# A post-norm transformer on eight cores: the mean squares by row and by column of token made apart, and one of them in the place of filler products

## The chip, the cores and the metric

The kernel runs on one Trainium2 chip, on all 8 of its cores at once. Each core takes 8 of the 64 images and computes them from the pixels to the last layer; the cores don't exchange anything. The time is in device microseconds (us), that of the slowest core. A core has a tensor engine (PE; its weight loads are shown as PEld), a vector engine (DVE), a scalar engine (ACT), POOL, and SP, which here only issues the DMAs.

## The reference, cut to what matters

An image becomes 5 tokens of 256 features (four from local windows and one class token). Eight layers follow, each of which is added to its input and normalised:

```python
def _layernorm(x, axis=-1, eps=1e-05):
    m = jnp.mean(x, axis=axis, keepdims=True)
    v = jnp.var(x, axis=axis, keepdims=True)
    return (x - m) / jnp.sqrt(v + eps)

h = _L0_tok_ref(pixel_values, ...)            # (64, 5, 256)
h = _layernorm(h + _L0_attn_ref(h, ...))      # z 1: state space; then the experts use h
h = _layernorm(h + _L0_ffn_ref(h, ...))       # z 2: top 2 of 8 experts; then attention 1
h = _layernorm(h + _L1_attn_ref(h, ...))      # z 3: attention 1; then the ternary layer
h = _layernorm(h + _L1_ffn_ref(h, ...))       # z 4: ternary weights, x rounded by its row's maximum
h = _layernorm(h + _L2_attn_ref(h, ...))      # z 5: attention 2; then the coupling layer
h = _layernorm(h + _L2_ffn_ref(h, ...))       # z 6: coupling net, 3 cycles; then attention 3
h = _layernorm(h + _L3_attn_ref(h, ...))      # z 7: gated linear attention; then the last layer
h = _layernorm(h + _L3_ffn_ref(h, ...))       # 256 -> 1024 -> 1024 -> 1024 -> 256
```

## The kernel before, in words

A core holds its 40 tokens with the features on the partitions: `z` is 128 x (2 x 40), two tiles of features side by side. The weights that write a layer's output are made to have a mean of zero first, so that the sum `z` of a layer has no mean left to take away, and the norm between two layers is `z` times 1/sqrt(mean square + eps). The scaling is put off: the next layer's first products take the unscaled `z`, and the root is multiplied in afterwards, while the products run.

The root is wanted in two shapes. Where a product's result has the features on the partitions and the tokens along the columns (attention 1, coupling, attention 3, and `z` itself), it is wanted along the columns, the same on every partition: `rstd`, 128 x 40. Where the result has the tokens on the partitions (the experts, attention 2, the last layer, the ternary layer's row maxima), it is wanted by row: `root_tok`, 128 x 1. Tokens stand there on partitions 0 to 39 and again on 64 to 103, for two groups of columns.

- ACT squares `z` into `sq` (`norm`, L1667, with the square at L1670).
- PE's `squares` (L438) makes both mean squares in one bank: by row with four products of 128 x 64 by 128 x 1 (L443, 8 instructions, as an f32 product is two), then along the columns with two products of a constant 1/256 by `sq`, 120 columns each (through `wide`, L433, 4 instructions). Only the last of them signals `msq`.
- ACT's `inverse_root` (L1661) takes the logarithm (L1663) and the exponential (L1665) of all 41 columns and signals `rstd`.
- DVE's `norm` (L1035) multiplies `z` by `rstd` into `h`, for the residual of the layer after.

This happens seven times, with `squares(0, 5)` to `squares(6, 7)` placed by hand among the first products of a layer. Nothing plans the order: each engine's program is written out, one function per layer, and runs in that order; engines meet at semaphores. `keep_warm(n, bank)` (L390) puts n products of 128 x 512 bf16 of zeros, which nobody reads, into PE's program at places where PE waits for others.

Around the norms stand: in the experts the gate's product and `up(0)` (L650); at their end `acc_s` (L1777), `centred_sum` (L446) and the residual (L1041); in attention 1 three `narrow` products (L699) and `layer` q1; in the ternary layer two transposes (L740), the row maximum, the scales (L1374 to L1380) and their spreading (L747); in attention 2 q2 and k2; in coupling the first product c1 and its neighbours; in attention 3 gk1 and q3; in the last layer `outer` (L949) with the silu of ACT (L1878) and the table load ahead of it, `hidden` (L968), and at the end products that turn `h[1]` (L1006), onto which L1021 adds the last layer.

SP issues all loads in order. The weights of attention 3 go into the buffer of the state space's weights, and so are issued only after z 1 (L1956). ACT takes the mean out of one of them (`wo3_centred`, L1676 to L1686) in attention 1, ahead of the square of z 3 in its program.

## Time and profile before

| | |
|---|---|
| median of 3 runs | 176.23 us (176.07 to 176.33) |
| profiled execution | 176.09 us |
| span, slowest core | 174.2 us (cores: 173.9 to 174.2) |
| busy, PE / PEld / DVE / ACT | 167.1 / 112.0 / 77.1 / 61.4 us |
| filler products, L393 | 134, 36.9 us busy |
| share of the chain that ended last | PE 86%, DVE 4%, DMA 4%, ACT 2% |
| granted TensorE clock, by core | 0.994 to 1.000 |
| DMA | 36.8 MB; nearly all of it before 115 us |

The span is from a core's first to its last instruction; about 1.9 us of the execution lie around it. PE's busy time holds the fillers, and a stretch in which PE is busy with them is one in which it waits. Starts below are us from the start of the core's own span.

### The profile page before, as it was taken

To read this page: it belongs to the slowest core of one execution; us is meant where nothing else is said; L and a number is where in the kernel's file an instruction comes from. 1 tells how busy PE (TensorE), PEld (TensorE's weight loads), DVE (VectorE), ACT (ScalarE), POOL (GpSimd) and SP (SyncE) were. 2 spreads that over 40 slices of the span, in tenths; PEclk is the share of its full clock that TensorE was granted. 3 is DMA by queue.
4 is the path that set the end of the run, shared out by engine and by line. 5 is a ranking of instruction groups with operands and counts; after the bars stand their busy time and mean duration, and the time that the engine had idled before them with its cause. 6 is when DMAs were issued, how large, how long until landed. Compare 5 with 4: busy or idle time off the path is not lost.

```text
span 174.2 us, 3057 instructions; the slowest of 8 cores (173.9 to 174.2 us)
## 1 busy us (share of the span) xinstructions
PE 167.1 (96%) x1236; PEld 112.0 (64%) x1236; DVE 77.1 (44%) x258; ACT 61.4 (35%) x153; POOL 4.6 (3%) x19
## 2 busy tenths in 40 slices
PE   6999999999999999999999999999999999999981
PEld 2667798888667744466656563687669867466640
DVE  0056673434896175330563346043564932522132
ACT  2046214387420161352073233143243724500041
POOL 6000000000000000000000200000000000000000
PEclk9999999999999999999999999999999999999998
DMA  5999999999999989999999999810000000000000
GB/s 141 226 316 315 348 342 351 347 332 325 347 350 353 354 283 334 345 328 339 351 330 351 334 332 295 315 45 0 0 0 4 0 0 0 0 6 0 0 4 9
DMA packets 3716, 36.81 MB, mean 211 GB/s; under 512 B 558, under 2 KB 726, under 8 KB 1782
## 3 DMA queue, kind: packets, MB, share of 16 engines
q1 hardware_dynamic: 3702, 36.61, 63.1%
q8 instruction: 10, 0.16, 0.4%
q14 instruction: 4, 0.03, 0.1%
HBM read 36.57 MB, written 0.04 MB: 210 GB/s over the span
## 4 chain that ended last, share of the span: by engine, by line
PE 86%; DVE 4%; DMA 4%; ACT 2%; issue 2%; SPq 1%; DVEq 0%
PE bank L393 16%; PE bank L411 9%; PE bank L978 8%; PE bank L433 6%; PE bank L657 6%; DMA WL<-in_first 4%; PE bank L673 3%; PE bank L596 3%; PE bank L602 2%; PE bank L508 2%; PE bank L398 2%; PE bank L473 1%; PE bank L426 1%; PE bank L1014 1%; PE bank L458 1%
## 5 line engine op out<-in xcount | busy, mean ns | idle before, releaser
L393 PE MATMUL bank<-filler 128*128 128x512 bf16 x134 | 36.9, 393 | 1.3 <-POOL filler L1897 1.3
L393 PEld LDWEIGHTS bank<-filler 128*128 128x128 bf16 x134 | 12.7, 108 | 12.3 <-issue 3.3
L1659 ACT ACT_TABLE_LOAD x12 | 15.4, 1283 | 0.9 <-PEq L2080 0.7
L978 PE MATMUL bank<-BIG,SCR 128*64 128x256 f32 x128 | 14.9, 383 | 0.0
L978 PEld LDWEIGHTS bank<-BIG,SCR 128*64 128x64 f32 x128 | 8.7, 137 | 4.7 <-issue 0.7
L657 PE MATMUL bank<-BIG,Z 128*64 128x384 f32 x64 | 10.9, 489 | 0.0
L657 PEld LDWEIGHTS bank<-BIG,Z 128*64 128x64 f32 x64 | 4.4, 137 | 5.1 <-issue 4.8
L1885 ACT ACTIVATE SCR<-SCR 128x256 f32<-128x256 f32 (+1 forms) x5 | 1.8, 372 | 13.9 <-DVE SCR L1600 11.4
L411 PE MATMUL bank<-WF,TOK 128*128 128x128 f32 x48 | 6.5, 281 | 0.1
L1670 ACT ACTIVATE SQ<-Z 128x80 f32<-128x80 f32 x6 | 1.6, 271 | 14.1 <-DVE Z L1258 6.8
L411 PEld LDWEIGHTS bank<-WF,TOK 128*128 128x128 f32 x48 | 5.8, 191 | 1.1 <-DVE WF L1159 0.6
L473 PE MATMUL bank<-WL 128*128 128x288 f32 (+1 forms) x20 | 6.3, 459 | 0.2 <-DMA WL<-in_first 0.2
L1663 ACT ACTIVATE ST<-bank,SM 128x41 f32<-128x41 f32 (+1 forms) x8 | 2.4, 294 | 10.0 <-PE bank L433 9.4
L673 PE MATMUL bank<-BIG,SCR 128*64 128x256 f32 x48 | 5.8, 385 | 0.0
L411 PE MATMUL bank<-Z,MAM 128*128 128x128 f32 x48 | 5.8, 277 | 0.0
L602 PEld LDWEIGHTS bank<-WF,SCR 128*128 128x128 f32 x40 | 5.1, 191 | 1.1 <-issue 0.7
L473 PEld LDWEIGHTS bank<-WL 128*128 128x128 f32 (+1 forms) x20 | 4.0, 216 | 2.7 <-DMA WL<-in_first 1.7
L1041 DVE TENSOR_TENSOR Z<-bank,H 128x80 f32<-128x80 f32 x4 | 1.0, 242 | 10.5 <-PE bank L450 7.1
L411 PEld LDWEIGHTS bank<-Z,MAM 128*128 128x128 f32 x48 | 5.5, 192 | 0.1
L602 PE MATMUL bank<-WF,SCR 128*128 128x8 f32 x40 | 5.0, 251 | 0.0
L433 PE MATMUL bank<-SQ,SM 128*128 128x120 f32 x28 | 4.9, 298 | 0.0
L596 PE MATMUL bank<-padded_d,steps 64*128 64x256 f32 x36 | 4.8, 399 | 0.0
(375 smaller groups left out, 284.2 us busy)
## 6 DMA issues: line engine op xcount, KB each, us to landing
BIG<-in_w_exp SPq DMA_DIRECT2D x4, 2304.0 KB, 35.0
BIG<-in_w_fh SPq DMA_DIRECT2D x3, 2304.0 KB, 25.9
WL<-in_w_l SPq DMA_DIRECT2D x1, 4096.0 KB, 57.0
MAM<-in_w_l SPq DMA_DIRECT2D x1, 2192.0 KB, 28.1
MAM<-in_w_mam SPq DMA_DIRECT2D x1, 2176.0 KB, 19.6
TOK<-in_w_f SPq DMA_DIRECT2D x1, 2048.0 KB, 39.1
WF<-in_w_f SPq DMA_DIRECT2D x1, 1729.0 KB, 22.0
TOK<-in_w_tok SPq DMA_DIRECT2D x1, 1536.0 KB, 14.4
```

Source lines behind the costliest of these rows:

```text
L393: pe.matmul(BANK[bank], filler[:, 0:P], filler[:, :], start=True, stop=True)
L398: ins = pe.matmul(out, w[:, k, m * P:(m + 1) * P], x[:, k], start=(k == 0), stop=(k == kt - 1))
L411: ins = pe.matmul(out, w[:, k, (at + i) * P:(at + i + 1) * P], over(x[:, k], times), start=(k == 0 and not onto), stop=(k == CT - 1), skip ...
L433: ins = pe.matmul(out[rows], w(k), over(x(k), times), start=(k == 0 and not onto), stop=(k == kt - 1), skip_group_check=onto)
L473: ins = pe.matmul(BANK[m][:, 0:NP], conv_in[0:r, k, m * P:(m + 1) * P], conv_in[0:r, k, C:], start=(k == 0), stop=(k == KCT - 1))
L508: ins = pe.matmul(BANK[4 + m][:, 0:NP], w["la_wkv"][:, k, m * P:(m + 1) * P], pen[:, k], start=(k == 0), stop=(k == CT - 1))
L596: ins = pe.matmul(BANK[bank + half][:, side * HALF_DI:(side + 1) * HALF_DI], at_step[r, t], x[r], start=True, stop=True)
L602: ins = pe.matmul(tokens(BANK[1][:, m * N:(m + 1) * N])[:, :, t], hs[t][:, m * P:(m + 1) * P], tokens(c_own)[:, :, t], start=True, stop=True)
L657: ins = pe.matmul(BANK[bank][g * G:(g + 1) * G, 0:HID], x[k], w[2 * j + g][name][:, k], start=(k == 0), stop=(k == CT - 1))
L673: ins = pe.matmul(BANK[7][g * G:(g + 1) * G, 0:C], gT[j % 2][:, i, g * G:(g + 1) * G], w[2 * j + g]["W2"][:, i], start=(j == 0 and i == 0) ...
L978: ins = pe.matmul(BANK[bank + chunk][og * G:(og + 1) * G, 0:C], a[:, j, g], wh[name][:, 4 * g + j, at:at + C], start=(n == 0), stop=(n == 7))
L1659: act.preload_act_table_set(name)
```

## The change

- `squares` makes the mean square along the columns alone and signals `msq`; the new `squares_by_row` makes the one by row alone and signals `msq_row`. On ACT `norm` becomes `squared`, `roots` (40 columns, signals `rstd`) and `roots_by_row` (one column, signals `root`).
- By row alone, where the columns' root isn't used: the last layer. Along the columns alone: attention 1, coupling, attention 3. Both, apart: the experts (by row at the start, along the columns after the last `down`, in the place of three fillers), the ternary layer (by row first, then along the columns; three fillers fewer), attention 2 (by row at the start, along the columns after v2, in the place of three of four fillers).
- In attention 1 `squares(1, 1)` moves ahead of the second and third narrow product (two fillers fewer after q1); in coupling and attention 3 it moves between the two products of the first tile (`between` in `wide`).
- DVE's `norm(0)` moves to the end of the experts, `norm(3)` to behind pT_0; `norm(6)` goes. For the last residual PE transposes `z` between the two hidden layers, DVE scales it by row into `otok`, and one product with the identity puts it into the bank, in the place of the two products of L1006.

The core of the diff (indentation cut; left out: two lists that give the signals `z_turned` and `z_rooted` their places):

```diff
--- before
+++ after
@@ -426,10 +426,12 @@
 
-    def wide(bank, w, x, kt, signal=None, at=0, apart=N, rows=slice(0, P), onto=False):
+    def wide(bank, w, x, kt, signal=None, at=0, apart=N, rows=slice(0, P), onto=False, between=None):
...
         for k in range(kt):
+            if k == 1 and between:
+                between()
@@ -438,10 +440,15 @@
         pe.wait_ge(*S.given("sq", i + 1))
+        wide(BANK[bank], lambda k: inv256, lambda k: sq[:, k], CT, "msq", apart=G)
+
+    def squares_by_row(i, bank):
+
+        pe.wait_ge(*S.given("sq", i + 1))
...
             for g in range(2):
-                pe.matmul(BANK[bank][g * G:(g + 1) * G, N:N + 1], sqp[:, k], sm("inv256"), start=(k == 0), stop=(k == CT - 1))
-        wide(BANK[bank], lambda k: inv256, lambda k: sq[:, k], CT, "msq", apart=G)
+                ins = pe.matmul(BANK[bank][g * G:(g + 1) * G, N:N + 1], sqp[:, k], sm("inv256"), start=(k == 0), stop=(k == CT - 1))
+        ins.then_inc(S["msq_row"], 1)
@@ -645,7 +652,7 @@
         two_groups(BANK[6], x, wr, CT, NE, at=(0, 0)).then_inc(S["gate"], 1)
-        squares(0, 5)
+        squares_by_row(0, 5)
@@ -686,7 +693,7 @@
 
-        keep_warm(3, 6)
+        squares(0, 5)
@@ -703,11 +710,11 @@
         narrow(BANK[2][0:HD1, 0:N], 0)
+        squares(1, 1)
...
         narrow(BANK[2][0:HD1, 2 * N:3 * N], 2).then_inc(S["kv1_in"], 1)
-        squares(1, 1)
         layer(BANK[3], w["wq"], z, N, "q1")
-        keep_warm(4, 0)
+        keep_warm(2, 0)
@@ -739,9 +746,10 @@
         ins.then_inc(S["x_tok"], 1)
+        squares_by_row(2, 7)
...
         average(BANK[0][:, 0:1], bias_in, "bias_mean")
-        keep_warm(6, 3)
+        keep_warm(3, 3)
@@ -770,7 +778,7 @@
             if k == 0:
-                squares(3, 1)
+                squares_by_row(3, 1)
@@ -803,7 +811,8 @@
         ins.then_inc(S["v2"], 1)
-        keep_warm(4, 0)
+        squares(3, 6)
+        keep_warm(1, 0)
@@ -843,8 +852,8 @@
         pe.wait_ge(*S.given("z", 5))
-        wide(BANK[2], lambda k: w["cn1"][:, k, 0:P], lambda k: z[:, k], CT, apart=2 * N)
-        squares(4, 1)
+        wide(BANK[2], lambda k: w["cn1"][:, k, 0:P], lambda k: z[:, k], CT, apart=2 * N,
+             between=lambda: squares(4, 1))
@@ -899,8 +908,8 @@
         pe.wait_ge(*S.given("z", 6))
-        wide(BANK[2], lambda k: w["gk1"][:, k], lambda k: z[:, k], CT, "gk1", rows=slice(0, RANK))
-        squares(5, 1)
+        wide(BANK[2], lambda k: w["gk1"][:, k], lambda k: z[:, k], CT, "gk1", rows=slice(0, RANK),
+             between=lambda: squares(5, 1))
@@ -954,7 +963,7 @@
         outer("w1", 2, 0, 0)
-        squares(6, 7)
+        squares_by_row(6, 7)
@@ -999,12 +1008,13 @@
         hidden(0, "h1", 2, f1g, "f1g", "fx_0")
+        for m in range(CT):
+            ins = pe.transpose(BANK[5][0:N, m * P:(m + 1) * P], z[:, m], ident)
+        ins.then_inc(S["z_turned"], 1)
...
 
-        pe.wait_ge(*S.given("h", 7))
-        for m in range(CT):
-            pe.matmul(BANK[5][0:N, m * P:(m + 1) * P], h[1][:, m], ident, start=(m == 0), stop=(m == CT - 1),
-                      skip_group_check=True)
+        pe.wait_ge(*S.given("z_rooted"))
+        pe.matmul(BANK[5][0:N, 0:C], ident[0:N, 0:N], otok, start=True, stop=False, skip_group_check=True)
@@ -1259,7 +1269,7 @@
         dve.wait_ge(*S.given("gate"))
-        dve.wait_ge(*S.given("rstd", 1))
+        dve.wait_ge(*S.given("root", 1))
@@ -1288,7 +1298,6 @@
         dve.wait_ge(*did.latest())
-        norm(0, h[1])
@@ -1319,6 +1328,8 @@
         turned(PAIRS - 1)
+        norm(0, h[1])
+        dve.wait_ge(*did.latest())
@@ -1370,7 +1381,7 @@
         dve.wait_ge(*did.latest())
-        dve.wait_ge(*S.given("rstd", 3))
+        dve.wait_ge(*S.given("root", 2))
@@ -1401,10 +1412,9 @@
             dve.wait_ge(*S.given("k2", half + 1))
-            dve.wait_ge(*S.given("rstd", 4))
+            dve.wait_ge(*S.given("root", 3))
...
                 .then_inc(*did(f"k2r_{half}"))
-        norm(3, h[0])
@@ -1426,9 +1436,11 @@
         copy(pT[:, 0:2], tiles(BANK[4], P)).then_inc(*did("pT_0"))
+        norm(3, h[0])
...
         copy(o2.rearrange("p (d half) n -> p half d n", half=2)[:, 0, :, 0:N], tiles(BANK[0], N, 4)).then_inc(*did("o2c"))
+        dve.wait_ge(*did.latest())
@@ -1624,13 +1636,15 @@
         turned(0, 1)
-        norm(6, h[1])
...
                 turned(i + 1, 1)
+                dve.wait_ge(*S.given("z_turned"))
+                dve.wait_ge(*S.given("root", 4))
+                ts(otok, BANK[5][0:N, 0:C], root_tok[0:N], None, ALU.mult).then_inc(*did("z_rooted"))
@@ -1664,12 +1678,19 @@
 
-    def norm(i, bank, square=True):
-        if square:
-            act.wait_ge(*S.given("z", i + 1))
-            act_fn(sq, z, ACT.Square).then_inc(*did("sq"))
+    def squared(i):
+        act.wait_ge(*S.given("z", i + 1))
+        act_fn(sq, z, ACT.Square).then_inc(*did("sq"))
+
+    def roots(i, bank):
+
         act.wait_ge(*S.given("msq", i + 1))
-        inverse_root(root_all, ln_all, BANK[bank][:, 0:N + 1], "rstd")
+        inverse_root(rstd, ln_all[:, 0:N], BANK[bank][:, 0:N], "rstd")
+
+    def roots_by_row(i, bank):
+
+        act.wait_ge(*S.given("msq_row", i + 1))
+        inverse_root(root_tok, ln_all[:, N:N + 1], BANK[bank][:, N:N + 1], "root")
@@ -1759,7 +1780,8 @@
             exponential(t)
-        norm(0, 5)
+        squared(0)
+        roots_by_row(0, 5)
@@ -1775,14 +1797,18 @@
         act_fn(acc_s, BANK[7][:, 0:C], ACT.Identity, accum_out=row_sum[:, 0:1]).then_inc(*did("moe_acc"))
-        norm(1, 1)
+        roots(0, 5)
+        squared(1)
+        roots(1, 1)
...
         less_mean(weight(MAM, W_L3, "wo"), 4, 0, "wo3_centred")
-        norm(2, 1)
+        squared(2)
+        roots_by_row(1, 7)
+        roots(2, 1)
@@ -1792,11 +1818,12 @@
         act_fn(inv_s, BANK[4][:, 0:N], ACT.Copy, scale=sm("l1_scale")).then_inc(*did("inv_copied"))
-        norm(3, 1)
+        squared(3)
+        roots_by_row(2, 1)
...
         act.wait_ge(*S.given("q2"))
-        act.wait_ge(*S.given("rstd", 4))
+        act.wait_ge(*S.given("root", 3))
@@ -1805,6 +1832,7 @@
         act_fn(v2, BANK[7], ACT.Copy, scale=root_tok).then_inc(*did("v2c"))
+        roots(3, 6)
@@ -1813,7 +1841,8 @@
         act_fn(acc2, BANK[5][:, 0:C], ACT.Identity, accum_out=row_sum[:, 0:1]).then_inc(*did("acc2"))
-        norm(4, 1)
+        squared(4)
+        roots(4, 1)
@@ -1845,7 +1874,7 @@
         table("natural_log_exp_and_others")
-        norm(5, 1, square=False)
+        roots(5, 1)
@@ -1866,12 +1895,13 @@
         inverse_root(rs3, osq, tiles(BANK[4], N, 4), "o3_rstd")
-        norm(6, 7)
+        squared(6)
+        roots_by_row(3, 7)
...
         act.wait_ge(*S.given("f1x"))
-        act.wait_ge(*S.given("rstd", 7))
+        act.wait_ge(*S.given("root", 4))
```

## Rows read from the trace of the kernel before

**Rows 1.** The view of cores: first to last instruction, granted TensorE clock.

```profile
core 0: 173.9 us, clock 0.995
...
core 3: 174.2 us, clock 0.994
```

**Rows 2.** The chain of waits, core 2: start, duration (us), engine and line.

```profile
59.86 0.27 PE bank L443 x8
60.13 0.64 PE bank L433 x4
...
78.93 0.75 PE bank L393 x3
...
93.01 0.30 PE bank L740 x2
...
114.74 0.33 PE bank L443 x8
...
118.01 0.25 PE bank L857 x2
...
166.37 0.32 PE bank L1006 x3
```

**Rows 3.** Timeline, core 2, 79 to 83 us: start, duration, engine; [idle before <-releaser].

```profile
79.26 0.19 ACT L1777 ACTIVATION_READ_ACCUMULATOR SCR<-bank 128x1 f32 x1
...
80.40 0.24 DVE L1041 TENSOR_TENSOR Z<-bank,H 128x80 f32<-128x80 f32 x1 [3.62 <-PE bank L450]
...
82.38 0.30 ACT L1663 ACTIVATE ST<-bank,SM 128x41 f32<-128x41 f32 x1 [1.43 <-PE bank L433]
...
82.71 0.24 ACT L1665 ACTIVATE ST<-ST 128x41 f32<-128x41 f32 x1
...
83.05 0.27 DVE L1329 TENSOR_TENSOR SCR<-bank,ST 16x120 f32<-16x120 f32 x1 [2.41 <-ACT ST L1665]
```

**Rows 4.** DMA issues of core 3, then core 6: KB, us from issue to landing.

```profile
MAM<-in_w_l SPq DMA_DIRECT2D x1, 2192.0 KB, 29.4
...
MAM<-in_w_l SPq DMA_DIRECT2D x1, 2192.0 KB, 27.0
```

**Rows 5.** Timeline of ACT around 89 us: core 3 (two rows), then core 0.

```profile
89.08 0.42 ACT L1676 ACTIVATE MAM<-MAM 128x256 f32<-128x256 f32 x1 [0.59 <-DMA MAM<-in_w_l]
...
92.81 0.27 ACT L1670 ACTIVATE SQ<-Z 128x80 f32<-128x80 f32 x1
...
89.05 0.42 ACT L1676 ACTIVATE MAM<-MAM 128x256 f32<-128x256 f32 x1 [1.09 <-DMA MAM<-in_w_l]
...
92.63 0.25 ACT L1670 ACTIVATE SQ<-Z 128x80 f32<-128x80 f32 x1
```

**Rows 6.** Timeline, core 2, the ternary layer: the weight load behind the scales.

```profile
95.86 0.52 PEld L747 LDWEIGHTS bank<-SM,SCR 40*128 40x128 f32 x4 [0.42 <-DVE SCR L1380]
```

**Rows 7.** Timeline, core 2, the second attention: idle time ahead of two copies.

```profile
108.49 0.38 ACT L1809 ACTIVATE SCR<-bank 128x256 f32<-128x256 f32 x1 [0.87 <-PE bank L811]
...
109.83 0.33 DVE L1431 COPY SCR<-bank 128x160 f32<-128x160 f32 x1 [1.15 <-PE bank L827]
```

**Rows 8.** Timeline, core 2, the third attention: the gate's second product.

```profile
131.88 0.52 PEld L433 LDWEIGHTS bank<-SCR,MAM 16*128 16x128 f32 x4 [0.24 <-DVE SCR L1521]
```

**Rows 9.** Timeline, core 2, the last feed-forward layer.

```profile
146.94 1.28 ACT L1659 ACT_TABLE_LOAD   x1
...
149.15 0.14 PEld L947 LDWEIGHTS bank<-SM,SCR 128*128 128x128 f32 x1 [0.55 <-DVE SCR L1615]
...
163.31 0.42 DVE L1600 TENSOR_TENSOR SCR<-bank,BIG 128x256 f32<-128x256 f32 x1 [2.33 <-PE bank L978]
...
171.57 0.20 ACT L1665 ACTIVATE SCR<-SCR 40x1 f32<-40x1 f32 x1
```

**Rows 10.** Windows, core 2: length, busy (PE, PEld, DVE, ACT, POOL), PEclk, DMA, GB/s.

```profile
101.20:104.90 3.70, 3.70 (x60) 2.76 (x56) 1.87 (x5) 1.25 (x2) 0.00 (x0) 1.00 0.99 324
...
170.60:172.10 1.50, 0.00 (x0) 0.00 (x0) 0.87 (x3) 0.50 (x2) 0.00 (x0) 1.00 0.00 0
```

More of the change, by code:

```diff
@@ L119 @@
     "pe_attention3": "gk1 q3 gk2 k3 v3 g3 s3*4 ms3 wo3",
-    "pe_last_ffn": "w1_0 w2_0 w1_1 f_turned_0_0_0 w2_1 f_turned_0_0_1 f_turned_0_1 h1_0 f_turned_1_0 h1_1 f_turned_1_1 h2_0 f_turned_2_0 h2_1 f_turned_2_1_0 f_turned_2_1_1 w3 z_out",
+    "pe_last_ffn": "w1_0 w2_0 w1_1 f_turned_0_0_0 w2_1 f_turned_0_0_1 f_turned_0_1 h1_0 f_turned_1_0 h1_1 z_turned f_turned_1_1 h2_0 f_turned_2_0 h2_1 f_turned_2_1_0 f_turned_2_1_1 w3 z_out",
     "dve_tokenizer": "cls_z pe_1 red pe_var red_var pec*2 redn cls_xc kq*2 la_shift*2 cls_n aggT lo lo_var lon gqm gs_shift "
@@ L129 @@
     "dve_attention3": "gk1c q3c g_diff pr3 g3_scaled o3 o3n",
-    "dve_last_ffn": "f1x f1g_0*2 f1x_1 fT_0_0*2 f1g_1 fT_0_1 h1_scaled_0 fT_1_0 h1_scaled_1 fT_1_1 h2_scaled_0 fT_2_0 h2_scaled_1*2 fT_2_1*2 acc3 out_var out_ready",
+    "dve_last_ffn": "f1x f1g_0*2 f1x_1 fT_0_0*2 f1g_1 fT_0_1 h1_scaled_0 fT_1_0 h1_scaled_1 fT_1_1 z_rooted h2_scaled_0 fT_2_0 h2_scaled_1*2 fT_2_1*2 acc3 out_var out_ready",
     "act_tokenizer": "pe_0 pe_sq_0 pe_sq_1 pe_mean2 red_sq pe_rstd red_rstd pen*2 cls_sq q_copied la_exp*2 cls_rstd lo_sq lo_mean2 "
```

## Prediction

> **What bounds the kernel now.** I read the page's head and its view of cores first [rows 1]: the span is 174.2 us, cores differ by 0.3 us, and the granted clock is about 1. The profiled execution took 176.09 us, so 1.9 us lie around the span. I forecast against that execution; it is 0.14 us under the median of 176.23, and I make nothing of that.
>
> Next the chain of waits [rows 2]. From the first layers to the end it is almost all PE, which says little, because PE fills its waits with fillers. What counts is who releases PE after each norm, and that is read from the timelines. Between two layers the path is: `z`, square, row products (8 instructions, 0.27 to 0.33 us), column products (4 instructions, 0.63 to 0.65 us at all seven norms), logarithm, exponential, first use. The row products stand ahead of the column products, and the logarithm waits for both.
>
> Last I read ACT's timelines of several cores around 89 us, as a load lands there [rows 4, 5]. That turned out to decide the slowest core.
>
> **Experts, their end, attention 1.** At the start only the row root is wanted. The four column instructions (0.64) go, `up(0)` starts that much earlier, and PE then runs on without a break to the last `down`: -0.64 [rows 2]. The gate's path on DVE gets its root as much earlier, so it is not late.
>
> At the end of the experts the column products (0.64) take the place of three fillers (0.75, from 78.93 [rows 2]). ACT reads the accumulator until 79.45, and `centred_sum` waits for that before and after, so PE loses nothing. But the residual, at 80.40 before, now waits for roots too: column products from 78.93 to 79.57, logarithm at 79.6, then the 0.67 from logarithm to first DVE use (82.38 to 83.05), then DVE's norm of 0.24 and a step of 0.05: 80.56 [rows 3]. That is +0.16. From below it is 0 (the roots hide behind `centred_sum`), from above +0.4 (another semaphore step at each of four engines); I take +0.16.
>
> In attention 1 the columns' root no longer stands behind two narrow products and the row products. `z` is done at 80.64, the square takes 0.27 and ends at 80.95 [rows 3, 5], about as one narrow product does; with a step of 0.07, the column products and 0.04 the logarithm starts at 81.70 instead of 82.38: -0.68. Sum to here: -1.16, if nothing else is late.
>
> **The load that is late next.** ACT takes the mean out of the attention 3 weights before it may square z 3. On core 3 this work started at 89.08, when the DMA landed, 29.4 us after its issue, and on core 0 at 89.05, after 1.09 us of waiting [rows 4, 5]. It takes 3.58 us (89.05 to the square at 92.63 on core 0). The issue follows z 1, which doesn't move. So core 3's square can come at 89.08 + 3.58 = 92.66 instead of 92.81: it keeps 0.15 of the 1.16. Core 0 keeps nothing, but it is 0.3 us shorter. Core 6's load took 27.0 us and leaves it nearly all. The slowest core is then core 3, and the terms above are worth 0.15 to it, whatever the +0.16 turns out to be.
>
> **Ternary.** The row products now signal by themselves, so the scales wait 0.63 us less (the column products); one-column ACT work is a little shorter (exponential 0.20 against 0.24 [rows 9, 3]), 0 to 0.05. The weight load behind the scales was released by DVE, not by PE's queue [rows 6]. PE's queue in front of it loses three fillers, some 0.7 us, while its other work stays, so it would allow that much. DVE's norm needs the column root, which ACT makes right after: it comes as the last scale is done, at no cost; should it be late, it is by less than one ACT step (0.3). I take -0.65.
>
> **Attention 2.** Four column instructions go from between the halves of q2, whose products are a chain without a break: -0.63. They come back behind v2, where four fillers stood and DVE's softmax is awaited; with the one filler kept they are about as long as those four (0.64 + 0.25 against 4 x 0.25). ACT's two root steps (0.55) fall in the 0.87 us of idle time ahead of its copy, DVE's norm (0.24) in 1.15 us [rows 7]. Without that cover they would cost up to 0.6.
>
> **Coupling.** The column products move ahead, so the root is 0.64 us earlier, but after it PE is queue-bound: its products run without a break through 118.01, and the first gelu is done before PE asks for it [rows 2]. Only the row products leave this queue: -0.33 (0.27 at their cheapest [rows 2]; 0.64 if the root led).
>
> By a rule of the Trainium skill (TensorE: Matmul & The Clock Gate, "Wait — 56ns, not 53.3ns?"), start to start never drops below about 25 ns however few the columns. As an estimate from that page the eight instructions would be worth 0.20 here and the whole gain 0.13 less; the trace shows 34 to 41 ns each, and it decides.
>
> **Attention 3.** The root comes 0.61 us earlier (row products and half of gk1 behind it). The next weight load had waited 0.24 us for DVE [rows 8], so PE's queue, shorter by 0.33, allows 0.33 + 0.24 = 0.57. I take -0.55, with 0.33 as the small end and 0.61 as the large one.
>
> **Last layer.** Start: the column products go, and the table load ahead of silu, which is on the path, starts 0.64 to 0.69 us earlier; the product behind it was released by DVE, with PE idle for 0.55 us before it [rows 9]. I take -0.69. End: two transposes join PE's unbroken stream, +0.30 [rows 2]. One product with the identity (two instructions of 256 columns, as many columns as a filler's 512 at 0.25) replaces 0.32: -0.07 [rows 2]. Together +0.23; from below it is -0.07 (the transposes fit behind a weight load), from above +0.6 (each new product at 0.3). DVE's scaling of 40 x 256 (0.42, as L1600 takes from a bank; even twice that) falls in L1600's wait of 2.33 us and costs nothing [rows 9].
>
> **Sum, core 3:** -0.15 - 0.65 - 0.63 - 0.33 - 0.55 - 0.69 + 0.23 = -2.77 us. 176.09 - 2.77 = 173.3 us.
>
> **Rivals.**
>
> *No late load.* If the attention 3 weights land before about 88.0 on all cores, all of -1.16 counts: 176.09 - 2.77 + 0.15 - 1.16 = 172.3. For it: core 6's 27.0 us; landing times differ by 2.4 us between cores in one execution. Against it: the slowest of eight counts, and two cores had waited already.
>
> *Half of it.* Each norm gains only its row products or its narrow remainder, because another engine was just as late: 0.3 instead of 0.63 to 0.69 in ternary, attention 2 and the last layer (1.07 less), 0.33 instead of 0.55 in attention 3: 174.6. Or the load lands 1 us later, as the hidden weights behind it are issued 0.64 us earlier: every us after 89.1 is a us, 174.3. Against the first: the releasers named above are DVE and PE themselves, with idle time in front [rows 6, 8, 9].
>
> *Nothing.* The change doesn't do what it says: the norms were hidden already, and only fillers change places. Against it: PE's weight loads stand idle for the roots. About 176.1.
>
> *Slower: the clock.* Eleven fillers go, and core 3's PE will stand idle for about 1 us before the ternary row products, since z 3 is ready at 91.7 and its square comes at 92.7. If the granted clock fell to 1.2 GHz there, a stretch of attention 2 such as 101.2 to 104.9, busy for all of its 3.7 us at full clock [rows 10], would take twice as long: 176.09 - 2.77 + 3.7 = 177.0. It decides from 2.8 us of such work on. Against it: at the end PE did nothing for 1.5 us at a granted clock of 1.00 [rows 10], and everything around the new gap is dense. The skill's page on TensorE ("Part 1: The HAM clock gate") has it that the throttled state is the default and activity releases it, which is why fillers can be worth their place; the trace shows no fall after a gap of this length.
>
> **How the numbers follow.** Forecast, 173.3 (172.9 to 173.8): 0.52. No late load, 172.3 (172.0 to 172.8): 0.21. Half of it, 174 to 175.2: 0.18. Nothing: 0.04. Slower: 0.05. From 172.1 to 174.6 holds all of the first, nearly all of the second and more than half of the third, 0.83. A measurement of this kernel can't tell 0.2% (0.35 us) from no change: faster 0.92, same 0.04, slower 0.04.
>
> **What would show it.** At all norms the logarithm follows `z` by 0.6 us less. On the slowest core ACT waits for the DMA of the attention 3 weights, PE stands idle before the ternary row products, and the stretch from z 1 to the square of z 3 hardly shrinks, while on the core with the earliest landing it shrinks by about 1.1. z 4 to z 5 shrinks by 0.6, z 5 to z 6 by 0.33, z 6 to z 7 by 0.55, the last layer by 0.5. I am wrong if the landing doesn't hold the slowest core, if the z-to-z stretches shrink by row products only, or if the granted clock falls behind the gap.

## The result and the profile after

The changed kernel takes 175.73 us (median of 6, 173.34 to 177.93); the kernel before 176.45 (6, 176.07 to 177.7). The ratio is 0.987 (95% interval 0.983 to 0.992). Ratios, here and below, leave out disturbed executions (a whole die at a lower clock, or over 1.5% above the fastest of the kernel), which here are the three of 176.6 and more, each with one core at a lower clock; the median counts them. So the sign was forecast, but the median stands outside the range of 172.1 to 174.6; of the three executions that the ratio counts, one lies inside it, at 173.34, and two just above, at 174.71 and 174.86.

The view of cores of the profiled execution (176.7 us) shows why [rows 1]:

```profile
core 0: 170.4 us, clock 0.998
...
core 4: 171.4 us, clock 1.000
core 5: 174.9 us, clock 0.975
```

Seven cores have spans of 170.4 to 171.4, where before had 173.9 to 174.2. Core 4 has the span of the forecast (173.3 less the 1.9 us around the span is 171.4), in part by luck, as the section on the prediction shows. Core 5 is 3.5 us behind core 4, with a lower clock. In four of the other five executions it is core 3, 6, 3 and 1, with clocks of 0.975, 0.976, 0.990 and 0.990; in the one of 173.34 no clock is below 0.993.

**Where the cores that kept their clock gained.** DVE's timeline has one row for every `z`, the input of a norm. Core 0 of after, then core 2 of before, each with DVE's last operation:

```profile
58.42 0.24 DVE L1268 TENSOR_TENSOR Z<-bank,H 128x80 f32<-128x80 f32 x1 [1.77 <-PE bank L644]
...
79.09 0.24 DVE L1051 TENSOR_TENSOR Z<-bank,H 128x80 f32<-128x80 f32 x1
...
90.82 0.24 DVE L1051 TENSOR_TENSOR Z<-bank,H 128x80 f32<-128x80 f32 x1 [1.31 <-PE bank L411]
...
95.37 0.24 DVE L1408 TENSOR_TENSOR Z<-SCR 128x80 f32<-128x80 f32 x1
...
110.57 0.24 DVE L1051 TENSOR_TENSOR Z<-bank,H 128x80 f32<-128x80 f32 x1 [3.59 <-PE bank L457]
...
125.23 0.24 DVE L1524 TENSOR_TENSOR Z<-SCR 128x80 f32<-128x80 f32 x1
...
140.53 0.24 DVE L1051 TENSOR_TENSOR Z<-bank,H 128x80 f32<-128x80 f32 x1 [2.07 <-PE bank L398]
...
167.92 0.54 DVE L1662 TENSOR_SCALAR SCR<-bank,SCR 40x256 f32<-40x256 f32 x1 [0.60 <-ACT SCR L1679]
```

```profile
59.13 0.24 DVE L1258 TENSOR_TENSOR Z<-bank,H 128x80 f32<-128x80 f32 x1 [1.77 <-PE bank L637]
...
92.61 0.24 DVE L1041 TENSOR_TENSOR Z<-bank,H 128x80 f32<-128x80 f32 x1 [1.31 <-PE bank L411]
...
97.80 0.24 DVE L1397 TENSOR_TENSOR Z<-SCR 128x80 f32<-128x80 f32 x1
...
113.67 0.24 DVE L1041 TENSOR_TENSOR Z<-bank,H 128x80 f32<-128x80 f32 x1 [3.52 <-PE bank L450]
...
129.01 0.24 DVE L1512 TENSOR_TENSOR Z<-SCR 128x80 f32<-128x80 f32 x1
...
144.46 0.24 DVE L1041 TENSOR_TENSOR Z<-bank,H 128x80 f32<-128x80 f32 x1 [2.07 <-PE bank L398]
...
171.81 0.54 DVE L1648 TENSOR_SCALAR SCR<-bank,SCR 40x256 f32<-40x256 f32 x1 [0.60 <-ACT SCR L1665]
```

With z 2 of before at 80.40 [rows 3], the starts subtract to (us):

| stretch | before | after | change | forecast |
|---|---|---|---|---|
| z 1 to z 2, experts | 21.27 | 20.67 | -0.60 | -0.48 |
| z 2 to z 3, attention 1 | 12.21 | 11.73 | -0.48 | -0.68 |
| z 3 to z 4, ternary | 5.19 | 4.55 | -0.64 | -0.65 |
| z 4 to z 5, attention 2 | 15.87 | 15.20 | -0.67 | -0.63 |
| z 5 to z 6, coupling | 15.34 | 14.66 | -0.68 | -0.33 |
| z 6 to z 7, attention 3 | 15.45 | 15.30 | -0.15 | -0.55 |
| z 7 to the end | 27.35 | 27.39 | +0.04 | -0.46 |
| sum, no late load | | | -3.18 | -3.78 |

z 1 itself, which the change doesn't touch, comes at 58.36 to 59.13 on the cores of after and at 58.52 to 59.13 on those of before. So spans of single cores differ by up to 0.8 us for that alone, and the stretches are the better measure.

**What core 5 lost.** The DMA landing of the attention 3 weights, cores 0 and 5 (KB, us from issue to landing) [rows 4]:

```profile
MAM<-in_w_l SPq DMA_DIRECT2D x1, 2192.0 KB, 27.6
...
MAM<-in_w_l SPq DMA_DIRECT2D x1, 2192.0 KB, 29.9
```

ACT's timeline of core 5 [rows 5]:

```profile
88.88 0.42 ACT L1697 ACTIVATE MAM<-MAM 128x256 f32<-128x256 f32 x1 [2.15 <-DMA MAM<-in_w_l]
...
92.47 0.25 ACT L1683 ACTIVATE SQ<-Z 128x80 f32<-128x80 f32 x1
```

ACT waits 2.15 us for the landing, and the square of z 3 comes 3.59 us after it (3.58 forecast). On core 0 the weights are there and the square is at 91.10. PE, next in line, in its weight loads' timeline (cores 4 and 5, the ternary row products):

```profile
92.50 0.31 PEld L450 LDWEIGHTS bank<-SM,SQ 128*64 128x64 f32 x8 [1.06 <-ACT SQ L1683]
...
92.78 0.31 PEld L450 LDWEIGHTS bank<-SM,SQ 128*64 128x64 f32 x8 [1.59 <-ACT SQ L1683]
```

And the windows of core 5 behind that gap (columns as in [rows 10]):

```profile
92.50:93.50 1.00, 0.72 (x11) 0.70 (x12) 0.00 (x0) 0.49 (x3) 0.00 (x0) 1.00 0.98 350
...
94.50:101.00 6.50, 6.50 (x23) 2.62 (x23) 1.70 (x12) 1.12 (x4) 0.99 (x2) 0.50 0.98 327
101.00:102.00 1.00, 1.00 (x14) 0.50 (x12) 0.00 (x0) 0.36 (x2) 0.00 (x0) 0.92 0.99 313
```

The granted clock is still 1.00 right behind the gap, then 0.50 (1.2 GHz) from 94.5 to 101, in ternary and attention 2, and 1.00 again from 102. Core 4 idled 1.06 us and kept its clock. What the fall costs is read from z 3, z 4 and z 5 of core 5:

```profile
90.78 0.24 DVE L1051 TENSOR_TENSOR Z<-bank,H 128x80 f32<-128x80 f32 x1 [1.31 <-PE bank L411]
...
98.26 0.24 DVE L1408 TENSOR_TENSOR Z<-SCR 128x80 f32<-128x80 f32 x1
...
115.09 0.24 DVE L1051 TENSOR_TENSOR Z<-bank,H 128x80 f32<-128x80 f32 x1 [3.59 <-PE bank L457]
```

The two stretches are 7.48 and 16.83, where core 0 has 4.55 and 15.20: 4.56 us more. The longer wait is 1.38 of it (1.59 against the 0.21 of core 0), and the clock the other 3.2. On core 4 the first stretch is 5.40, longer by 0.85, which is its wait alone (1.06 less 0.21).

So two theories were left to test: the late load opens the gap that costs the clock; or the changed kernel simply has too few fillers, wherever its loads land.

### The profile page after: what moved, and what is told of

Same layout as the page of the kernel before. It is cut to its first block, busy times and chain, and to the rows that moved or that the text cites. A ratio compares the mean times of both kernels' runs of the same rounds, so it can differ in the third digit from the quotient of the medians.

```text
span 174.9 us, 2987 instructions; the slowest of 8 cores (170.4 to 174.9 us)
## 1 busy us (share of the span) xinstructions
PE 166.4 (95%) x1197; PEld 110.5 (63%) x1197; DVE 77.4 (44%) x258; ACT 62.7 (36%) x159; POOL 4.6 (3%) x19
## 4 chain that ended last, share of the span: by engine, by line
PE 71%; DMA 17%; DVE 4%; ACT 4%; issue 2%; POOL 0%; SPq 0%; DVEq 0%; POOLq 0%
DMA MAM<-in_w_l 17%; PE bank L393 14%; PE bank L411 9%; PE bank L987 8%; PE bank L435 5%; PE bank L480 3%; PE bank L603 3%; PE bank L609 2%; PE bank L515 2%; PE bank L398 2%; PE bank L778 2%; PE bank L426 1%; PE bank L1024 1%; PE bank L523 1%; PE bank L644 1%
## 5 line engine op out<-in xcount | busy, mean ns | idle before, releaser
L393 PE MATMUL bank<-filler 128*128 128x512 bf16 x123 | 36.2, 411 | 1.3 <-POOL filler L1927 1.3
L393 PEld LDWEIGHTS bank<-filler 128*128 128x128 bf16 x123 | 12.0, 111 | 10.6 <-issue 2.9
L480 PE MATMUL bank<-WL 128*128 128x288 f32 (+1 forms) x20 | 5.8, 448 | 0.0
L1677 ACT ACTIVATE ST<-bank,SM 128x40 f32<-128x40 f32 (+1 forms) x11 | 3.1, 281 | 7.6 <-PE bank L450 4.5
L1794 ACT ACTIVATE SCR<-bank,ST 128x384 f32<-128x384 f32 x4 | 2.3, 582 | 6.8 <-PE bank L664 6.8
L435 PE MATMUL bank<-SCR,WF 128*128 128x120 f32 (+2 forms) x24 | 4.7, 299 | 0.0
## 6 DMA issues: line engine op xcount, KB each, us to landing
MAM<-in_w_l SPq DMA_DIRECT2D x1, 2192.0 KB, 29.9
```

The lines of the kernel that those rows point to most:

```text
L393: pe.matmul(BANK[bank], filler[:, 0:P], filler[:, :], start=True, stop=True)
L435: ins = pe.matmul(out[rows], w(k), over(x(k), times), start=(k == 0 and not onto), stop=(k == kt - 1), skip_group_check=onto)
L480: ins = pe.matmul(BANK[m][:, 0:NP], conv_in[0:r, k, m * P:(m + 1) * P], conv_in[0:r, k, C:], start=(k == 0), stop=(k == KCT - 1))
```

## Experiments

Each group of kernels ran on one chip, with runs of the kernel before among them: their median was 177.17 us beside experiments 1 to 4, 177.78 beside 5 to 8 and 177.31 beside 9 and 10. Times are compared within a group, and stretches between two `z` across them. On the chip of 5 to 10 the kernel before also has executions in which cores at a clock of 0.994 and more reach spans of 175 to 176.0 us, which on the other chip came once; so ratios aren't set against each other across groups either.

**1. Load first** (the changed kernel; two lines swapped).

```
+            sync.dma_start(MAM[:, 0:N_L3], w_l3).then_inc(S["l3_w_in"], 16)
             sync.dma_start(WF3[:, :], w_f3).then_inc(S["f3_w_in"], 16)
-            sync.dma_start(MAM[:, 0:N_L3], w_l3).then_inc(S["l3_w_in"], 16)
```

> The changed kernel with one swap on SP: the attention 3 weights (w_l3) are issued before w_f3 instead of behind it. Theory (late load): in the changed kernel the load of w_l3 is what holds some cores before the ternary layer, PE then stands idle for up to 1.3 us, and on such a core the granted clock falls to 1.2 GHz for some 7 us, which costs it 3.5 us. With 1.73 MB less ahead of it, at 320 to 350 GB/s, w_l3 lands some 5 us earlier, at 82 to 85 us; ACT never waits for it, z 3 is followed by its square within 0.3 us on every core, no core's mean clock is under 0.99, all spans are 170.2 to 171.3 us, and the time is 172.3 to 173.0 us in every run. Rival (the clock falls by itself, on some core in some executions, whatever the gap): cores with a mean clock of 0.975 and spans of 174 to 176 us turn up as often as before, in about half of the runs, and the median stays near 175.

172.84 us (172.79 to 173.19, 5 runs), ratio to before 0.977 (0.973 to 0.982). The longest span of every execution is 171.0 to 171.4, and no clock is below 0.993. The latest landing, core 2's (DMA issues), and the weight loads of its row products (timeline):

```profile
MAM<-in_w_l SPq DMA_DIRECT2D x1, 2192.0 KB, 24.0
```

```profile
92.13 0.31 PEld L450 LDWEIGHTS bank<-SM,SQ 128*64 128x64 f32 x8 [0.21 <-ACT SQ L1683]
```

Nothing waits for the load, PE's gap is 0.21 and the fall is gone: the first theory.

**2. The gap filled, the load left late** (the changed kernel).

```
+                keep_warm(5, 3)
                 squares_by_row(2, 7)
```

> The changed kernel with five fillers (keep_warm(5, 3)) ahead of the ternary layer's row products; the loads stay in their order. Late load theory: w_l3 lands as late as before and ACT still waits for it, but PE has no gap of more than about 0.5 us there, so the clock doesn't fall: every core's mean clock is 0.99 or more. The fillers delay the row products of the other cores by 0.9 to 1.1 us, so all cores end at 171.4 to 172.3 us and the time is 173.4 to 174.2 us with a spread of under 1 us. Rival (falls by themselves, or from the load's traffic and not from PE's gap): cores at a clock of 0.975 are still seen in about half of the runs, with times of 176 to 178 us.

173.88 to 174.34 us in the four undisturbed executions of six, longest spans 172.1 to 172.6, no clock below 0.993; ratio 0.984 (0.980 to 0.989). The load stays late: in the profiled execution it lands after up to 28.5 us, on core 1, and ACT waits 0.80 us for it. But no landing of that execution would have opened a long gap (in the changed kernel core 1 landed after 28.5 us too, and PE idled 0.29), so this experiment rests on counts: no fall in four executions, where the changed kernel had one core at 0.976 or less in three of six and at 0.990 in two more. The price is that of the fillers: z 3 to z 4 is 5.63 instead of 4.55, and the time 1.3 us above load first. This fits PE's idle time as what costs the clock, with the load only causing it; experiment 4 shows it more directly.

**3. Load first in the kernel before.** The same two lines, nothing else.

> The kernel before with the same swap alone (w_l3 ahead of w_f3). Late load theory: before, the load held only the core with the latest landing, by up to 0.4 us, so nearly nothing changes: spans 173.6 to 174.3 us, time 175.9 to 176.3 us; but executions of the kernel before over 177 us, if they come from a core whose clock fell behind a late load, are gone. Set against the changed kernel with the swap, the difference is what the norms gain without the load: 3.3 to 3.8 us. Rival (the swap itself is worth time, or costs it in coupling, whose weights now land later): the time moves by more than 0.5 us.

177.04 us (from 175.96), ratio 0.999 (0.996 to 1.002). The part of the expectation that the executions above 177 would go was wrong: 6 of the 11 undisturbed ones still had a core at 0.989 or 0.990, some 1.2 us longer. There was a second weak place, which experiments 9 and 10 find.

**4. The load made later, in the kernel before.** 0.55 MB that nobody uses are loaded ahead of it.

```
             sync.dma_start(WF3[:, :], w_f3).then_inc(S["f3_w_in"], 16)
+            sync.dma_start(LATE[:, :], w_f1[:, 0:1100]).then_inc(S["late_in"], 16)
             sync.dma_start(MAM[:, 0:N_L3], w_l3).then_inc(S["l3_w_in"], 16)
```

> The kernel before with 0.56 MB of an unused load issued between w_f3 and w_l3, so that w_l3 lands some 1.7 us later, at 88.3 to 91 us. Late load theory: the kernel before then shows what the changed one showed: on cores where w_l3 lands after about 89.5, ACT waits for it, PE stands idle for 0.7 to 1.9 us ahead of the ternary layer's row products, and on those with more than about 1.2 us of it the granted clock falls to 0.5 shortly after; such cores have a mean clock of 0.975 and spans of 177 to 179 us. Time 177.5 to 180 us in most runs. Rival (the falls belong to the changed kernel, with its eleven fillers fewer): the cores lose only the wait, 0.5 to 1.9 us, their clock stays at 0.99 or more, and the time is 176.6 to 178.0 us.

179.55 us (178.46 to 181.24, 4 runs), ratio 1.010 (1.003 to 1.017, without the 181.24). Two of the four have a core at 0.978 or 0.980. The profiled execution: the weight loads of the row products in the timeline of core 2 (span 178.4), then of core 6, and a window of core 2 behind them:

```profile
94.22 0.31 PEld L444 LDWEIGHTS bank<-SM,SQ 128*64 128x64 f32 x8 [1.45 <-ACT SQ L1671]
...
93.96 0.31 PEld L444 LDWEIGHTS bank<-SM,SQ 128*64 128x64 f32 x8 [1.10 <-ACT SQ L1671]
```

```profile
96.00:102.00 6.00, 6.00 (x22) 2.54 (x20) 2.23 (x15) 1.12 (x4) 0.58 (x2) 0.50 1.00 339
```

The same fall in a kernel with all its old fillers. Core 6 idled 1.10 us there and kept a clock of 1.00 through 102. ACT waited for the late load on all eight cores (0.37 to 2.01 us), and the one that fell is the one with the longest gap in PE: so the wait for the load doesn't cost the clock by itself. Over all profiles, gaps of up to 1.10 us ahead of these products kept the clock, and the three of 1.45 to 1.59 (here, on core 5 of after and in experiment 10) lost it.

**5. Attention 3: the column products behind both gk1 products** (on 1).

```
-                wide(BANK[2], lambda k: w["gk1"][:, k], lambda k: z[:, k], CT, "gk1", rows=slice(0, RANK),
-                     between=lambda: squares(5, 1))
+                wide(BANK[2], lambda k: w["gk1"][:, k], lambda k: z[:, k], CT, "gk1", rows=slice(0, RANK))
+                squares(5, 1)
```

> The changed kernel with the attention 3 weights issued first (load first), and in attention 3 the column products behind the whole gk1 and not between its two products. In the changed kernel z 6 to z 7 shrank by 0.15 us where 0.55 was predicted. Theory A (the place between the two products costs: gk1 is whole only after the squares, its copy and the weight load of gk2 come later, and the squares take 0.64 there with a further wait of 0.20 for the square): gk2's load comes 0.15 to 0.4 us sooner after z 6, z 6 to z 7 goes from 15.30 to 14.9 to 15.15, the time falls by that against load first alone. Rival B (the root is the bound and gains nothing from the place): z 6 to z 7 becomes longer by up to the one gk1 product ahead, 0.1 to 0.2, and so does the time. Rival C (PE's queue of later products is the bound, the place is indifferent): 15.30, no difference.

z 6 to z 7 is 15.12 instead of 15.30: -0.18. How the place costs is read in the changed kernel's timelines, core 0: the squares' load, q3's, gk2's, and DVE's gated copy of gk1.

```profile
125.91 0.52 PEld L435 LDWEIGHTS bank<-SQ,SM 128*128 128x128 f32 x4 [0.20 <-DVE SQ L1527]
...
126.86 0.97 PEld L411 LDWEIGHTS bank<-Z,MAM 128*128 128x128 f32 x8 [0.20 <-issue]
127.94 0.52 PEld L435 LDWEIGHTS bank<-SCR,MAM 16*128 16x128 f32 x4
...
127.32 0.19 DVE L1533 TENSOR_TENSOR SCR<-bank,ST 16x40 f32<-16x40 f32 x1 [1.57 <-ACT ST L1679]
```

DVE is done at 127.51, and gk2 starts at 127.94, when PE's queue gets there: 0.20 is lost to the square, not ready when PE asks, and 0.20 at the change of shape ahead of q3. With the squares behind both gk1 products, core 0 of 5 has the squares' load and gk2's, where PE waits for DVE again:

```profile
126.98 0.52 PEld L435 LDWEIGHTS bank<-SQ,SM 128*128 128x128 f32 x4 [0.20 <-issue]
...
128.63 0.52 PEld L435 LDWEIGHTS bank<-SCR,MAM 16*128 16x128 f32 x4 [0.23 <-DVE SCR L1533]
```

Ahead of the squares 0.20 are still idle, now at the change of shape; the gap ahead of q3 is gone, and gk2 comes 2.54 us after z 6 instead of 2.71. The time, 173.04 us (172.82 to 173.25), has no run of load first beside it on this chip; the stretch shows the gain.

**6. The identity product behind the w3 products** (on 1; the transposes stay).

```
-                pe.wait_ge(*S.given("z_rooted"))
-                pe.matmul(BANK[5][0:N, 0:C], ident[0:N, 0:N], otok, start=True, stop=False, skip_group_check=True)
...
                 ins.then_inc(S["w3"], 1)
+                pe.wait_ge(*S.given("z_rooted"))
+                pe.matmul(BANK[5][0:N, 0:C], ident[0:N, 0:N], otok, start=True, stop=False, skip_group_check=True)
                 pe.wait_ge(*S.given("acc3"))
```

> The changed kernel with load first, and the product with the identity moved from ahead of the w3 products to behind them, where PE waits for DVE (0.53 us idle ahead of the last product). The transposes stay. Theory A (the end of the last layer was +0.75 instead of the predicted +0.23 because the new products stand in an unbroken stream of PE; the identity product and the two gaps of the weight loads around it, 0.39 and 0.40, take 0.48 from the end of the h2 products to the first w3 product): the last stretch from z 7 becomes 0.35 to 0.5 us shorter, the time 172.84 goes to 172.35 to 172.5. Rival B (DVE's scaling of the second half of h2 and its turning set the end, the identity product lies beside it): below 0.1 us.

172.45 us (172.38 to 172.7), 0.59 below experiment 5 on the same chip, though without that one's gain; z 7 to DVE's last operation is 26.69, 0.70 less than in after and more than the 0.35 to 0.5 of the first theory. In the changed kernel the weight loads of the transposes, of the h2 products behind them, of the identity product and of w3 read:

```profile
153.71 0.12 PEld L1012 LDWEIGHTS bank<-SM,Z 128*40 128x40 f32 x2 [0.38 <-issue]
154.03 1.49 PEld L987 LDWEIGHTS bank<-BIG,SCR 128*64 128x64 f32 x16 [0.21 <-issue]
...
162.13 0.15 PEld L1017 LDWEIGHTS bank<-SCR,SM 40*40 40x40 f32 x2 [0.39 <-issue]
162.68 0.63 PEld L1024 LDWEIGHTS bank<-WF,SCR 128*64 128x64 f32 x8 [0.40 <-DVE SCR L1651]
```

0.55 us from the identity product's load to w3's, where 0.25 was put down. Behind the w3 products (PE's timeline of 6) it fills PE's wait for DVE, and the last product follows at once:

```profile
164.61 1.08 PE L1022 MATMUL bank<-WF,SCR 128*64 128x256 f32 x8 [0.24 <-DVE SCR L1607]
165.63 0.62 PE L1029 MATMUL bank<-SCR,SM 40*40 40x256 f32 x2
166.22 0.63 PE L1031 MATMUL bank<-SCR,SM 128*40 128x256 f32 x2
```

**7. The coupling's row products alone left out** (the kernel of 3; ACT's root there is then of 40 columns).

```
-                squares(4, 1)
+                squares(4, 1, by_row=False)
```

> The kernel before with load first, and with one part of the change alone: in the coupling the four pairs of row products are left out (the column products stay behind the first cn1 products, where they were), and ACT's root is made of 40 columns. In the changed kernel z 5 to z 6 shrank by 0.68 us where 0.33 was predicted. Theory A (the row products cost PE's queue more than their own 0.27 us, about 0.5 with the weight loads' gaps at the change of shape, and a wait of 0.18 for DVE's sum goes too): z 5 to z 6 goes from 15.34 to 14.65 to 14.85 by the products alone. Rival B (they cost 0.27 to 0.33, and the rest of the 0.68 comes from the column products being moved ahead): 15.0. Kernel time against load first in the kernel before (176.0 on undisturbed cores): A 175.3 to 175.5, B 175.7. Beside it: if a core shows a granted clock of 0.989 here, as in most executions of the kernel before, the windows show where it falls; expected is the stretch around the ternary row products if that is the only weak place, another stretch if not.

z 5 to z 6, two rows of DVE:

```profile
113.62 0.24 DVE L1041 TENSOR_TENSOR Z<-bank,H 128x80 f32<-128x80 f32 x1 [3.52 <-PE bank L450]
...
128.44 0.24 DVE L1512 TENSOR_TENSOR Z<-SCR 128x80 f32<-128x80 f32 x1
```

14.82 against 15.34: eight instructions of one column were worth 0.52 (their row says 0.33 [rows 2]). By subtraction the other 0.16 of the coupling's 0.68 belong to the move ahead. 176.03 us, where the first theory had 175.3 to 175.5 from a run on the other chip; 3 of 8 undisturbed executions still have a core at 0.989 or 0.990.

**8. All moved** (on 1): experiments 5 and 6, the two transposes and DVE's scaling behind the last turned pieces of h2, and one filler fewer ahead of the spread of k1.

```
                         turn_piece(2, fx[1], 1, "fx_1", 1)
+                        for m in range(CT):
+                            ins = pe.transpose(BANK[5][0:N, m * P:(m + 1) * P], z[:, m], ident)
+                        ins.then_inc(S["z_turned"], 1)
...
-                keep_warm(2, 0)
+                keep_warm(1, 0)
```

> The changed kernel with load first, and four places together: the column products behind the whole gk1 (attention 3), the product with the identity behind the w3 products, the two transposes of z beside it behind the last turned pieces of h2 (PE waits 0.28 us there) with DVE's scaling behind the last copies, and one filler fewer ahead of the spread of k1 (0.14 to 0.2 in attention 1). If the terms of the first theory of the two single runs add up: 0.2 to 0.4 (attention 3) + 0.35 to 0.5 (identity) + 0.32 to 0.48 (transposes) + 0.14 to 0.2 = 1.0 to 1.5, so 171.3 to 171.8. Rival: the transposes' place behind the turned pieces delays the second half of the w3 products by 0.3 to 0.4 (DVE's copies are short), so half the gain of the last layer is lost: 171.9 to 172.2.

171.78 us (171.6 to 173.02, 6 runs), ratio 0.968 (0.964 to 0.972): faster than the kernel before, and below 5 and 6 beside it. z 2 to z 3 is 11.59 (-0.14), z 6 to z 7 15.12 (-0.18), z 7 to the end 26.21 (-1.18, of which 0.70 is the identity product's): 1.50 in all, the top of the first theory's range. The one execution above 171.9 is the profiled one, and its core 1 fell in the coupling:

```profile
118.50:119.00 0.50, 0.50 (x3) 0.23 (x2) 0.47 (x3) 0.04 (x1) 0.00 (x0) 0.50 0.00 0
```

PE is busy there by the profile, with fillers behind products of 8 to 120 columns; z 5 to z 6 took 16.15 (111.25 to 127.40) on this core, where the others have 14.66.

**9. The coupling's first cycle filled** (the kernel of 3).

```
-                keep_warm(1, 6)
+                keep_warm(2, 6)
                 bias(6, "cn_b3", 64)
                 pe.wait_ge(*S.given("c2_act"))
                 third()
+                keep_warm(2, 7)
```

> The kernel before with load first, and three fillers more in the first cycle of the coupling (one more ahead of the second bias, two behind the third product). With load first alone about half of the executions still had a core at a granted clock of 0.989, about 1.3 us longer; with all four places moved one core fell at 117.9 to 121.2, in the coupling. Theory A (the falls of the kernel before sit there too, behind the stretch of small products in the first cycle): with the fillers no core is at 0.989 any more, undisturbed cores are 0.3 to 0.7 us longer in z 5 to z 6 (15.34 before), the slowest cores spread by less than 0.5 us. Rival B (they sit elsewhere): about half of the executions still have a core at 0.989, and all are 0.3 to 0.7 us longer; where such a core is in the profile, its windows name the place.

177.07 us (176.87 to 177.34, 12 runs), no clock below 0.993 in any, where before, beside it, had a core below that in 12 of 17 and the kernel of 3, on the other chip, in 6 of 11. z 5 to z 6 is 16.09, 0.75 longer (0.3 to 0.7 expected): the fillers take what the missing falls give back, ratio 0.998 (0.996 to 1.001).

**10. One more profile of the kernel before.**

> The kernel before as it is, for one more profile: in most executions one core or more has a granted clock of 0.989 or less. Theory A: its windows show the fall in the first cycle of the coupling (118 to 124 us). Rival B: behind the late load, at the ternary row products (93 to 101), as on core 5 of the changed kernel. Rival C: another stretch. If no core falls in this execution, it says nothing.

179.22 us, four cores at 0.989 or 0.990. Windows of core 4, then of core 1, and the weight load of core 1's row products:

```profile
121.00:124.00 3.00, 3.00 (x11) 1.80 (x10) 1.90 (x9) 0.27 (x1) 0.00 (x0) 0.50 0.00 0
...
96.00:99.00 3.00, 3.00 (x9) 1.07 (x8) 0.89 (x6) 0.78 (x3) 0.00 (x0) 0.50 0.98 338
...
94.59 0.31 PEld L443 LDWEIGHTS bank<-SM,SQ 128*64 128x64 f32 x8 [1.58 <-ACT SQ L1670]
```

Both places in one execution of the kernel before: core 4 fell in the coupling (as 6 and 7 did), core 1 behind the late load (landed 90.68, PE idle 1.58 us). What a fall in the coupling costs, core 4's two rows:

```profile
113.50 0.24 DVE L1041 TENSOR_TENSOR Z<-bank,H 128x80 f32<-128x80 f32 x1 [3.52 <-PE bank L450]
...
130.31 0.24 DVE L1512 TENSOR_TENSOR Z<-SCR 128x80 f32<-128x80 f32 x1
```

16.81 instead of 15.34: 1.47 us. The slowest core, 7, fell in the coupling too, but it had also reached z 1 only at 60.84, where the others have 58.89 to 59.76; that part is not the clock.

## Why the prediction was right and wrong

**The clock: the step that failed.** The forecast saw that PE would stand idle for about 1 us ahead of the ternary row products, priced a fall at 3.7 us (about 3.2 measured, half of it in the ternary layer and half in attention 2, while the forecast priced it on a stretch of attention 2) and gave it 0.05. A gap of the length that it saw did keep the clock (core 4, 1.06 us); core 5's of 1.59 did not. The error is in the evidence: no fall in 1.5 us of idle time at the very end [rows 10]. But behind a gap the clock fell only later (core 5: clock 1.00 at 92.5 to 93.5, 0.50 from 94.5), and at the end nothing follows in which it could show. And it was judged by one core and one landing: the gap is as long as the latest of eight landings makes it (27.5 to 29.9 us here), so one core was enough, at 0.975 or 0.976 in three of six executions. The rival missed too, as it stood at 177.0, slower than before: those three executions came near it (176.6 to 177.9), but the other three were faster than any of before.

By the Trainium skill (TensorE: Matmul & The Clock Gate, "HAM oscillation — how this bites in real kernels"), a wait for a transfer between bursts of products can bring the throttle back. The traces agree in kind: 1.59 us of PE's idle time behind a late landing, then 0.50, and no such stretch with the load early (1). The waits of that section's example are longer, 3 to 5 us; here 1.45 to 1.59 were enough.

**The late load: right.** Named as next in line, with the square 3.58 us behind the landing (3.59). Core 4, which waited and kept its clock, has the forecast span of 171.4, but only in part for the reasons forecast: its stretches shrank by 2.33 (the 3.18 of the table less 0.85 of waiting) and not by 2.77, and its z 1, at 58.62, came 0.5 us sooner than that of core 2 of before, 59.13, which is luck. Load first makes the rival "no late load" true: 172.3 forecast, 172.84 measured, and the 0.5 lies in the terms that follow.

**Experts, attention 1.** -0.60 and -0.48 against -0.48 and -0.68. In attention 1 the root came early enough, but PE's queue was late next: q1 and two fillers stand ahead of the spread of k1. PE's load and DVE's last operation ahead of it, core 0 of after:

```profile
81.71 0.35 DVE L1345 TENSOR_TENSOR SCR<-SCR,SM 16x200 f32<-16x200 f32 x1
...
82.25 0.63 PEld L721 LDWEIGHTS bank<-SCR,SM 16*128 16x128 f32 x4 [0.42 <-DVE SCR L1345]
```

DVE is done at 82.06, and the load starts at 82.25. One filler fewer gave 0.14 back (8). The step took the root's gain whole and left out what PE's queue ahead of that load would allow. In the experts the last `down` ended 0.74 earlier where 0.64 was priced by busy time, and +0.14 came at their end (+0.16 forecast).

**Ternary, attention 2, start of the last layer: right.** -0.64, -0.67; z 7 to the first turned piece shrank by 0.71 (0.69 forecast).

**Coupling: term too small.** -0.33 forecast from the row products' own durations, -0.68 measured: they cost the queue 0.52 (7). By the Trainium skill's floor (same page, "Wait — 56ns, not 53.3ns?") they were estimated at 0.20; 0.52 lies above both, which a floor allows.

**Attention 3: term too large.** -0.55 forecast, -0.15 measured. The root did come sooner: DVE's gated copy stands 2.63 us after z 6 in before and 2.09 in after, 0.54 where 0.61 was forecast. What failed is the 0.57 that PE's queue was to allow: gk2's load came only 0.16 sooner, 2.71 after z 6 against 2.87, because the queue lost 0.20 twice around the products put between two others of another shape (5). Even behind both, the stretch gains only 0.33, the small end that was named.

**End of the last layer: term too small.** +0.23 forecast, about +0.75 measured (+0.04 in all, less the 0.71 of the start). Moved into PE's waits, the same two transposes and identity product gave back 1.18 (6 and 8).

The stretches' misses, +0.20 (attention 1), -0.35 (coupling), +0.40 (attention 3), +0.50 (last layer as a whole), -0.12 (experts) and -0.03 (the other two), make the 0.60 between -3.78 and -3.18.

What part of load first's 0.977 is the change itself, and what part the rarer falls, is read from undisturbed executions beside it: 175.81 to 176.19 before, 172.79 to 173.19 after, some 3.1 us, as the table's 3.18; the rest of the 4.3 us between the medians is falls that the kernel before has and this one lacked in 5 of 5. Why the changed kernel falls more seldom in the coupling (none in 17 executions of 1, 5 and 6, one of 6 in 8) was not settled: the row products that left alone don't explain it (7 still fell in 3 of 8). Nor is it known where the two cores of after at 0.990 fell, as neither execution was profiled.

## What to carry over

A step that ends a wait early must be followed to the next engine that was just in time: here it was a load of 2.2 MB, and swapping two issues left no fall in five executions, at a ratio of 0.977. Small products put into an unbroken stream of PE cost their change of shape as well as their columns; put them where PE waits for another engine. And before fillers go, look at the longest idle time that the latest of all cores' transfers can make.

## What had not been expected of the hardware

In these falls the clock fell on single cores, and not on a whole die: behind 1.45 to 1.59 us of idle time in PE's weight loads (1.18 to 1.31 in its products), for about 3 to 7 us at 1.2 GHz, worth some 3.2 us on core 5. It also fell where the profile shows PE busy, behind the coupling's stretch of small products (3 to 4 us at 1.2 GHz, 1.47 us), on three cores of one execution of the kernel before. That a mean clock of 0.989 against 1.00, easily read past in the view of cores, is over 1 us of a core's span had not been expected either.
